# Route stage of a graph and mixture kernel: another order of logits, slot numbers and ranks, other chunk sizes

**Profiler page.** One profiled execution on the slowest core, in us unless ns is written; L12 is line 12 of the kernel. 1 busy time (PEld: TensorE's weight loads), 2 busy tenths in 40 slices (PEclk: granted clock), 3 DMA queues, 4 the chain that ended last, 5 costly groups with the idle time before them and its releaser, 6 DMA issues. The chain is left out here.

```text
span 6993.0 us, 125771 instructions
## 1 busy us (share of the span) xinstructions
PE 4879.4 (70%) x22528; PEld 3533.8 (51%) x22529; DVE 4971.3 (71%) x11921; ACT 3579.8 (51%) x9081; POOL 4867.5 (70%) x5109
## 2 busy tenths in 40 slices
PE   4777777777766677777777766667776676766575
PEld 3555555555545455555555545445554554544464
DVE  6777777777776777777777777677766676776734
ACT  4555555555544555555555544444444444444322
POOL 3777777777773777777777774677777777777442
PEclk8877877788788787777788778788777888888587
DMA  7555555555554555555555554555555555554335
GB/s 211 159 157 161 157 156 158 156 161 158 157 155 114 157 159 157 161 156 157 155 158 160 158 153 114 153 152 152 149 149 148 151 153 147 150 144 135 120 117 184
DMA packets 613033, 1068.08 MB, mean 153 GB/s; under 512 B 201771, under 2 KB 402711, under 8 KB 612635
## 3 DMA queue, kind: packets, MB, share of 16 engines
q0 software_dynamic: 246464, 697.34, 37.7%
q1 hardware_dynamic: 315306, 320.19, 15.3%
q10 hardware_dynamic: 50992, 48.10, 2.2%
HBM read 935.93 MB, written 129.10 MB: 152 GB/s over the span
## 5 line engine op out<-in xcount | busy, mean ns | idle before, releaser
L603 POOL DMA_INDIRECT g_rows<-rows_d,idx x4848 | 4602.4, 949 | 1579.2 <-issue 1444.4
L1110 PE MATMUL sum_ps<-weighted,hot 128*128 128x264 f32 x10848 | 3562.9, 477 | 6.6 <-DVE weighted L827 3.8
L1110 PEld LDWEIGHTS sum_ps<-weighted,hot 128*128 128x128 f32 x10848 | 2392.1, 236 | 482.7 <-issue 87.3
L959 ACT ACTIVATE square<-row,neg_loc 128x128 f32<-128x128 f32 x5424 | 1722.3, 388 | 152.0 <-ACT hot L962 26.6
L827 DVE TENSOR_TENSOR weighted<-g_rows,ex_ps 128x1024 f32<-128x1024 f32 x1356 | 1620.8, 1217 | 168.7 <-ACT ex_ps L975 168.7
L1073 PE MATMUL turn_ps<-ident,e 128*128 128x128 f32 x339 | 134.4, 396 | 1533.5 <-DVE e L761 1533.5
L962 ACT ACTIVATE hot<-square,one 128x512 f32<-128x512 f32 x1356 | 978.9, 722 | 151.4 <-ACT square L959 1.4
L1073 PEld LDWEIGHTS turn_ps<-ident,e 128*128 128x128 f32 x339 | 55.4, 163 | 1708.5 <-issue 1007.3
L968 ACT ACTIVATE resc<-ex_ps 128x8 f32<-128x8 f32 x339 | 60.3, 178 | 1674.5 <-PE ex_ps L1093 1674.5
L845 DVE TENSOR_TENSOR acc<-acc,sum_ps 128x264 f32 x1356 | 576.4, 425 | 328.3 <-issue 281.7
L755 DVE TENSOR_TENSOR pre<-g_rows,er_ps 128x32 f32<-128x32 f32 x1356 | 208.4, 206 | 566.7 <-POOLq L587 335.7
(11 more groups left out here) (272 smaller groups left out, 5396.6 us busy)
## 6 DMA issues: line engine op xcount, KB each, us to landing
loc_row<-loc_d SPq DMA_DIRECT2D x339, 512.0 KB
g_rows<-rows_d,idx POOLq DMA_INDIRECT x4848
slots_d<-blank SPq DMA_DIRECT2D x226, 258.0 KB
flags<-flag_d SPq DMA_DIRECT2D x2712, 8.1 KB
m_xt<-xt_d ACTq DMA_DIRECT2D x147, 128.0 KB
x_slots<-slots_d SPq DMA_DIRECT2D x56, 258.0 KB, 2.8
rows_d<-g_rows SPq DMA_DIRECT2D x14, 924.0 KB, 4.2
c_y<-homes_d SPq DMA_DIRECT2D x14, 896.0 KB, 11.8
```

Source lines behind the costliest of these rows:

```text
L603: pool.indirect_dma_start(S.rows[:, at, :], None, T.rows_d[l], bass.IndirectOffsetOnAxis(ap=T.idx[:, u, k * LOT + j:k * LOT + j + 1].bitca ...
L959: nc.scalar.activation(S.square[:, j, :], T.row[:, :], ACT.Square, bias=at).then_inc(S.squared, 1)
L1110: i = nc.tensor.matmul(S.sum_ps[v % SUMS][:, 0:ROW], S.hot[:, u, t, :], S.weighted[:, u, t, :], start=(t % BT == 0), stop=(t % BT == BT - 1))
```

**Old kernel.**

- time, median of 3 runs: 6975.21 us (6970.77 to 6985.87)
- the profiled execution's own time: 6994.72 us
- its span in the trace: 6993.0 us
- mean granted TensorE clock: 0.797 of full speed
- GpSimd busy, whole span: 4867.5 us (70%)
- VectorE busy, whole span: 4971.3 us (71%)
- first operation of `route` on VectorE: 6488.90 us
- first transposes of `experts` on TensorE: 6693.40 us

**Task.**

```python
x = x + gnn(layernorm(x)) + mix(layernorm(x))
tokens = layernorm(x)
logits = tokens @ router_w.T                    # (6250, 8)
probs = softmax(logits)
rw, re = top_k(probs, 2)
rw = rw / rw.sum(-1)
x = x + tokens + sum(combine[:, e] * expert_e(tokens) for e in range(8))
```

**Modification.** The eight chunks become 3, 7, 7, 7, 7, 7, 7 and 4 tiles (before: 2, 5 and six times 7). On VectorE `normalise` is split into `average` and `statistics`, with the logits of the chunk before between them; its residual add comes behind the statistics and ahead of the inverse; `places(n - 1)` comes right behind `picks(n - 1)`. On ScalarE the Exp of the chunk before comes ahead of root and norm. On TensorE the rank matmuls of the chunk before come between the second and the third lot of transposes.

```diff
--- before.py
+++ after.py
@@ -64,7 +64,7 @@
 assert SLOTS * NT < NG - SLOTS
 EXPERTS = 8
 CHUNK_TILES = 7
-ROUTE_SIZES = (2, 5, 7, 7, 7, 7, 7, 7)
+ROUTE_SIZES = (3, 7, 7, 7, 7, 7, 7, 4)
 assert sum(ROUTE_SIZES) == NT
 UNIT, UNIT_BITS = 256, 8
 UNITS = (2 * NODES_PAD + EXPERTS * (UNIT - 1)) // UNIT
@@ -1567,7 +1567,7 @@
                 def chunk_of(n):
                     return T.acc[:, FIRST[n] * ROW:FIRST[n + 1] * ROW]
 
-                def normalise(n):
+                def average(n):
 
                     g = SIZES[n]
                     w = heads_of(chunk_of(n), HD + 1)
@@ -1579,6 +1579,11 @@
                                            d.unsqueeze(2).to_broadcast([P, g * HEADS, HD]), ALU.mult))
                     dve.wait_ge(x_in[n % IN], (n // IN + 1) * 16)
                     link(dve.tensor_tensor(y, y, graph[:, 0:g, :], ALU.add))
+
+                def statistics(n):
+
+                    g = SIZES[n]
+                    y = xin[:, n % IN, 0:g, :]
                     for t in range(g):
                         link(dve.bn_stats(st[:, t, :], y[:, t, :]), wait=t == g - 1)
                     for t in range(g):
@@ -1703,15 +1708,16 @@
                 dve.wait_ge(ready, 6 + 2 * len(resets))
                 link(dve.tensor_scalar(rank[:, :], T.row[:, 0:EXPERTS], float(EXPERTS), None, ALU.subtract))
                 for n in range(CHUNKS):
-                    normalise(n)
-                    if n > 1:
-                        places(n - 2)
+                    average(n)
+                    if n > 0:
+                        logits(n - 1)
+                    statistics(n)
+                    if n > 0:
+                        rest(n - 1)
                     inverse(n)
                     if n > 0:
-                        logits(n - 1)
-                        rest(n - 1)
                         picks(n - 1)
-                places(CHUNKS - 2)
+                        places(n - 1)
                 logits(CHUNKS - 1)
                 rest(CHUNKS - 1)
                 picks(CHUNKS - 1)
@@ -1734,14 +1740,13 @@
                     a.then_inc(tok_ready, 1)
 
                 for n in range(CHUNKS + 1):
-                    if n < CHUNKS:
-                        root(n)
-                        norm(n)
                     if n > 0:
                         g = SIZES[n - 1]
                         act.wait_ge(shifted, n)
                         nc.scalar.activation(prob[:, 0:g, :], lg[:, 0:g, :], ACT.Exp).then_inc(exp_done, 1)
                     if n < CHUNKS:
+                        root(n)
+                        norm(n)
                         need(act, lg_done, n)
                         for k in range(LOTS[n]):
                             m = min(2, SIZES[n] - 2 * k)
@@ -1752,9 +1757,9 @@
 
             @block.tensor
             def _(pe):
-                def turn(n):
+                def turn(n, first, end):
                     pe.wait_ge(tok_ready, n + 1)
-                    for k in range(LOTS[n]):
+                    for k in range(first, min(end, LOTS[n])):
                         m = min(2, SIZES[n] - 2 * k)
                         need(pe, turn_out, lots(n) if k < 2 else lots(n) + k - 1)
                         for c in range(FC):
@@ -1787,10 +1792,11 @@
                 pe.wait_ge(loaded, 16)
                 pe.wait_ge(ready, 2)
                 for n in range(CHUNKS):
-                    turn(n)
-                    score(n)
+                    turn(n, 0, 2)
                     if n > 0:
                         rank_picks(n - 1)
+                    turn(n, 2, LOTS[n])
+                    score(n)
                 rank_picks(CHUNKS - 1)
```

**Effect.** Run time stayed within half a per cent, down by 0.16%.

The changed kernel takes 6965.03 us (median of 20 runs, 6958.77 to 6969.47) against 6975.05 us (20 runs); the ratio is 0.9984, with a 95% interval of 0.9978 to 0.9990 (it is estimated from all runs, here and below, and need not equal the quotient of the medians). That is 10 us less by the medians, with an interval of about 7 to 15 us. The profiled execution spans 6960.5 us (before 6993.0).

The account below looks back on a forecast made before the run. GpSimd's 98 scatters were taken to end the route stage: slots at about 6537 plus 92 scatters at 1.45 us end at about 6670.5, 9 us earlier; 6975 - 8.5 gives about 6967 us, range 6955 to 6982.

Parts of the forecast that it names:

- GpSimd's scatters bound the stage: Route stage: GpSimd ends last with 98 indirect scatters, the last 84 back to back at 1.42 us each before the change.
- The first slots 27.1 us into the stage: Route stage, VectorE: the first slot numbers for GpSimd were put at 6516 on the profile's clock.
- The order was to save 7 us: Ahead of the first slots: the third chunk's average and statistics fall away, about 8 us; waiting for ranks adds about 1.
- the three tiles more: Ahead of the first slots: the first two chunks have three tiles more, costing about 3.5 us.
- A turn becomes a chain of about 21.4 us, no shorter than before.: Route stage, one chunk's turn: transposes, ranks, scores, logits, statistics, residual add, inverse, normalising and hand-overs sum to about 21.4 us.
- the table loads of ScalarE: Route stage, ScalarE: table loads hide behind the statistics.
- The second batch 48.1 us into the stage: Route stage: the seven-tile chunk's slots come at about 6537 on the profile's clock, one 21.4 us turn after the first.
- the 9 us forecast: End of the route stage: GpSimd's scatters end at about 6670.5 on the profile's clock, 9 us earlier.
- 8.5 us forecast: Whole kernel: what follows the route stage moves forward, 6975 - 8.5, about 6967 us.
- 92 scatters at 1.45 us, done 133.4 us later.: GpSimd behind the seven-tile chunk's slots at about 6537: 92 scatters at 1.45 us each, ending at about 6670.5.
- The rival, a turn of 25.5 us that starves GpSimd.: Route stage: a longer chain, 25.5 us a turn, starves GpSimd between batches; end near 6698, kernel 6994 us; slower given 0.09.

**Why the prediction was right, and where its terms missed.**

The forecast was 6967 us and a change within 0.2%; measured were 6965.0 us and 0.16% less. The mechanism was the one named; several of its terms were off, and some of the misses cancel.

**The main cause of the 10 us.** GpSimd ends the route stage with 98 indirect scatters, and it was idle ahead of its first three batches (a batch is the scatters of one chunk); the change takes 15.7 us of that idle time away and gives 3.9 us back in the scatters. First slot numbers came 4.2 us earlier (26.3 us into the stage instead of 30.5), the second batch 5.0 us earlier (45.2 instead of 50.2) and with 14 scatters instead of 10, after which GpSimd never waited again. The stage ended at 178.8 us instead of 190.6. With everything of the change left in but the slot numbers half a turn later, it ended at 189.7 us and the kernel took 0.9994 of the time before (0.9984 to 1.0004). The new order with the chunk sizes of before gained 8.0 us in the stage, the new sizes in the order of before 5.3, and both together 11.8 and not 13.3.

**That GpSimd's scatters bound the stage, back to back from the third batch on.** Right, and so was the remark that VectorE delivered as fast as GpSimd used the numbers up: before, GpSimd took up the third to the sixth batch 0.3 us after their numbers were ready. In the changed kernel the scatters run back to back from the second batch on.

**The first slots 27.1 us into the stage.** Measured 26.3, but the nearness is in part luck. The order was to save 7 us (8 less 1 for the ranks) and saved 8.8 with the sizes of before; the three tiles more were to cost 3.5 us and cost 4.6 in the new order.

**"A turn becomes a chain of about 21.4 us, no shorter than before."** This missed: the turn is 20.24 us. Transposes, ranks and the last copy were summed to 5.1 us (4.1 and 1) and took 4.54 from the first transpose to the first score, as the ranks run while ScalarE copies the transposes out. That is half of the miss. The rest is small: hand-overs of 0.2 us instead of 0.4, and 0.1 us or less at each of the logits, the statistics, the residual add (1.93 us from its start to the inverse, put down as 2.02) and the inverse. That the table loads of ScalarE would cost nothing was right: the one ahead of the root ended at 6521.17 us, the root began at 6522.73.

**The second batch 48.1 us into the stage.** This is the term of the sum that was mis-sized: it came at 45.2 us. Of the 2.9 us, 0.8 come of the first batch. Another 1.0 come of the router scores of that chunk, which took 3.53 us in the profiled execution; in an execution of the changed kernel with three more bn_stats in later turns only they took 6.14 us, and the second batch began at 46.3 us. The other 1.1 us are the shorter chain. In the stage the 9 us forecast became 11.8 for that reason. Of the kernel's time this can't be said: 8.5 us forecast and 10.0 measured both lie in the interval of 7 to 15 us.

**92 scatters at 1.45 us, done 133.4 us later.** They took 133.6 us. The size was right, but no reason was given for 1.45 us where the kernel before showed 1.42, and it is no fixed price: in the six kernels with the new chunk sizes the 92 scatters took 128.2 to 133.8 us. At the 21.2 us turn, with the new sizes alone, they took 130.5 us and 14 of them fitted in a turn; in the changed kernel, at 20.24 us, only 13 did, with 6.6 us in the three long ones of a turn (2.77, 1.75 and 2.06). So this microsecond of VectorE's turn bought nothing at GpSimd: of the slot numbers of the last chunk, ready at 152.8 us, the first scatter began at 168.9. It is the place of the scatters in the turn that decides, and not the turn's length alone: with six bn_stats added in each turn, 2.06 us of extra work for VectorE at the same turn, the three long scatters took 5.3 us (1.87, 1.75 and 1.70), 14 fitted in 20.25 us, and the stage ended earlier (174.9 us).

**The rival, a turn of 25.5 us that starves GpSimd.** It did not happen; VectorE does wait twice a turn (1.8 us for ranks and 0.7 for logits), but these waits replace the 2.9 us for Exp.

What stays open is what the turn's length is worth. It was never moved by a full microsecond with all else equal: with 1.02 us of bn_stats added to it, it grew to 20.67 us only, as the router scores ran faster, and the stage ended at 180.0. That the early slot numbers and their larger second batch are the gain rests on the new sizes in the old order (5.3 us gained at an unchanged turn) and on the late slot numbers (gain gone). That a shorter turn brings nothing more is seen in the changed kernel alone, where GpSimd, at 13 scatters a turn, fell behind VectorE. Where 14 fitted, a batch came every 21.2 us at the longer turn and every 20.25 us at the shorter one, so there GpSimd kept step with VectorE's turn. All readings of the stage are from one profiled execution of each kernel.

**What to carry to other kernels.**

Where a slow consumer at the end of a pipeline works without a gap once it is fed, look at its idle time before that: the gain is in how early its first full batch arrives and in how large it is. Making the producer's turn shorter afterwards helps only as long as the consumer keeps step; here it filled a queue (16 us between the last slot numbers and their first scatter). Size the first chunks together with the order: small first chunks come early but run the consumer dry, and the order alone gave 8.0 of 11.8 us. Count what the consumer needs per batch beside the producer's own long operations, and not its undisturbed time (1.45 us a scatter here against 1.27), and look where in the producer's turn they meet: the same turn held 13 scatters or 14.

**What the runs showed of the hardware.**

A GpSimd indirect scatter whose instruction begins while VectorE is in a tensor_tensor on two SBUF inputs does not end before that operation has, and then 0.84 to 0.95 us later; this holds in all eight traces for every scatter that began inside such an operation of 1.2 us or more. VectorE of the changed kernel, the multiply and the add of one average:

```profile
6534.58 2.03 DVE L1578 TENSOR_TENSOR k_graph<-acc,k_den 128x1792 f32<-128x1792 f32 x1
6536.64 2.02 DVE L1581 TENSOR_TENSOR k_x<-k_x,k_graph 128x1792 f32<-128x1792 f32 x1
```

GpSimd beside it:

```profile
6533.41 0.97 POOL L1549 DMA_INDIRECT slots_d<-k_tok,k_slot_i  x1 [0.30 <-issue]
6534.68 2.77 POOL L1549 DMA_INDIRECT slots_d<-k_tok,k_slot_i  x1 [0.30 <-issue]
6537.76 1.75 POOL L1549 DMA_INDIRECT slots_d<-k_tok,k_slot_i  x1 [0.30 <-issue]
6539.82 0.97 POOL L1549 DMA_INDIRECT slots_d<-k_tok,k_slot_i  x1 [0.30 <-issue]
```

The multiply ends at 6536.61 and the scatter at 6537.45; the add ends at 6538.66 and the next scatter at 6539.51. A scatter that had begun ahead of the operation was not held: with six bn_stats added in each turn, one took 0.97 us with the multiply under way in 0.7 us of it. Nor does an operation hold a scatter that began in the one before it: the first long scatter above ends while the add is under way. So the price depends on the moment, 0 to 1.8 us, and one more or less of them fits into a turn. VectorE's bn_stats, with one input, held none. The Trainium skill, page "SBUF — State Buffer", section "Who interferes with whom", says that a VectorE instruction with two SBUF inputs contends with a GpSimd instruction that reads SBUF, and one with at most one input outside the two-port modes doesn't. These rows agree with both: an indirect scatter takes its slot numbers from SBUF.

The router scores of a seven-tile chunk, 28 matmuls, took 6.14 us at a granted clock of 0.50 of full speed (the lower of its two levels, 1.2 GHz) and 3.53 at 0.91 (for the most part at the higher one, 2.4 GHz). These are the windows of both in the changed kernel (start and end, length, busy us and instructions of PE, PEld, DVE, ACT and POOL, granted clock, DMA share, GB/s):

```profile
6493.70:6497.30 3.60, 3.53 (x28) 3.44 (x28) 3.46 (x6) 1.27 (x1) 2.33 (x1) 0.91 0.11 40
6512.90:6519.00 6.10, 6.10 (x28) 6.01 (x28) 5.31 (x8) 1.22 (x1) 4.46 (x3) 0.50 0.12 43
```

With three more bn_stats in VectorE's turn, the same matmuls went from 6.14 us (granted 0.50) to 3.72 (0.86) in the first turn that held them, and TensorE had been idle for 10.7 us ahead of that chunk's transposes, against 9.6 in the chunk before. The idle time alone does not explain it: in the changed kernel a chunk behind 11.1 us of idle time took 6.14 us, and with the new sizes in the old order one behind 10.0 us took 3.37 (granted 0.95) and another behind 10.0 us took 6.14. Which level a chunk gets is left open here. Of the 1.02 us added to a turn 0.43 were left in it, as a faster TensorE made good the rest.
